# Halving a V projection and reordering transposes in the head loop of a transformer block

**Profile.** One profiled execution on the slowest core, in us unless ns is written; L12 is line 12 of the kernel. 1 busy time (PEld: TensorE's weight loads), 2 busy tenths in 40 slices (PEclk: granted clock), 3 DMA queues, 4 the chain that ended last, 5 costly groups with the idle time before them and its releaser, 6 DMA issues.

```text
span 980.9 us, 29745 instructions
## 1 busy us (share of the span) xinstructions
PE 946.8 (97%) x12770; PEld 750.2 (76%) x12770; DVE 808.0 (82%) x928; ACT 629.0 (64%) x1171; POOL 435.4 (44%) x408
## 2 busy tenths in 40 slices
PE   7999999999999999999999999989999999999997
PEld 5677777777777777777777777756778889888886
DVE  4689999999988899999999999998769888454433
ACT  4767767777787677767777677886555455343322
POOL 5116655565444356855566544542332365500000
PEclk9999999999999999999999999999999999999999
DMA  8696466367353747736564564872110011100000
GB/s 184 179 195 158 110 119 148 81 143 163 73 127 80 168 94 146 152 73 136 119 131 110 109 136 89 174 188 50 46 43 1 1 34 42 34 1 23 22 22 22
DMA packets 178115, 96.28 MB, mean 98 GB/s; under 512 B 141120, under 2 KB 158016, under 8 KB 177600
## 3 DMA queue, kind: packets, MB, share of 16 engines
q1 hardware_dynamic: 177984, 94.38, 43.1%
HBM read 56.60 MB, written 12.58 MB: 71 GB/s over the span
## 4 chain that ended last, share of the span: by engine, by line
PE 50%; issue 20%; POOL 16%; DVE 8%; ACT 4%; DMA 1%; SPq 1%; POOLq 0%; DVEq 0%; ACTq 0%
PE W L683 11%; PE SC L763 9%; PE SC L654 6%; PE W L773 5%; POOL X L508 4%; POOL QKT L454 4%; PE W L620 4%; PE W L940 3%; PE SC L751 3%; POOL OTF L496 2%; PE W L710 2%; PE W L630 2%; DVE nmax L1277 2%; POOL QKT L451 2%; DVE PR L1282 1%
## 5 line engine op out<-in xcount | busy, mean ns | idle before, releaser
L1026 ACT ACTIVATE PR<-SC,nmax 128x1024 f32<-128x1024 f32 x256 | 285.6, 1115 | 149.1 <-DVE nmax L1277 148.7
L1277 DVE TENSOR_REDUCE nmax<-SC 128x1 f32<-128x1024 f32 x256 | 303.3, 1208 | 34.7 <-PE SC L654 32.2
L1282 DVE STREAM_TRANSPOSE PR<-PR 128x1024 f32<-128x1024 f32 x256 | 303.9, 1221 | 4.5 <-ACT PR L1026 0.6
L683 PE MATMUL W<-PR,V 32*64 32x256 f32 x8192 | 239.3, 379 | 5.3 <-ACT VST L1006 2.0
L683 PEld LDWEIGHTS W<-PR,V 32*64 32x64 f32 x8192 | 195.8, 132 | 44.8 <-issue 28.2
L508 POOL TENSOR_TENSOR X<-f_raw,X 128x512 f32<-128x512 f32 x128 | 161.6, 1291 | 146.5 <-ACT f_raw L1054 146.5
L654 PE MATMUL SC<-QKT 64*128 64x512 f32 x768 | 221.4, 416 | 3.2 <-ACT PR L1026 3.1
L654 PE MATMUL SC<-QKS 64*128 64x512 f32 x768 | 220.5, 416 | 2.2 <-ACT PR L1026 2.1
L654 PEld LDWEIGHTS SC<-QKT 64*128 64x128 f32 x768 | 130.8, 185 | 34.4 <-ACT PR L1026 12.4
L654 PEld LDWEIGHTS SC<-QKS 64*128 64x128 f32 x768 | 130.6, 185 | 32.7 <-ACT PR L1026 13.4
L496 POOL TENSOR_TENSOR OTF<-OTF 128x512 f32<-128x512 f32 x28 | 36.0, 1284 | 170.0 <-ACT OTF L1042 170.0
(11 more groups left out here) (140 smaller groups left out, 1623.3 us busy)
## 6 DMA issues: line engine op xcount, KB each, us to landing
V<-scratch_v SPq DMA_DIRECT2D x128, 256.0 KB, 4.9
QKS<-QKT SPq DMA_DIRECT2D x96, 256.0 KB, 4.1
scratch_v<-VST SPq DMA_DIRECT2D x32, 256.0 KB, 3.6
wo<-in_L_xattn_sa_wo_dram SPq DMA_DIRECT2D x64, 64.0 KB, 3.6
f_raw<-in_L_xattn_ff_w_dram SPq DMA_DIRECT2D x12, 256.0 KB, 2.9
X<-in_x_dram SPq DMA_DIRECT2D x4, 512.0 KB, 4.8
w_raw<-in_L_xattn_sa_wk_dram SPq DMA_DIRECT2D x16, 128.0 KB, 4.9
w_raw<-in_L_xattn_sa_wq_dram SPq DMA_DIRECT2D x16, 128.0 KB, 3.9
```

What stands on the lines that cost most here:

```text
L683: last = mm(W[cols, a, on:on + 2 * P], V4[s][rows, blk, :], PR[rows, NT * s:NT * s + NT, Q * blk:Q * blk + Q], start=(blk < 2), stop=(blk ...
L1026: nc.scalar.activation(PR[:, NT * s + t, :], SC[t % 2][:, :], ACT.Exp, bias=nmax[:, t % 4:t % 4 + 1], accum_out=den[:, s, t:t + 1]).then_i ...
L1277: V.tensor_reduce(nmax[:, t % 4:t % 4 + 1], SC[t % 2][:, :], AX, ALU.max, negate=True).then_inc(d_max, 1)
L1282: V.transpose(tile, tile).then_inc(d_tr, 1)
```

**Starting point.**

- median of 3 runs: 983.62 us (982.76 to 984.42)
- the profiled execution: 982.76 us, span 980.9 us
- PE busy: 946.8 us (97%)
- DVE busy: 808.0 us (82%)
- ACT busy: 629.0 us (64%)
- POOL busy: 435.4 us (44%)
- row maxima on DVE, L1277, 256: 303.3 us, mean 1208 ns
- transposes on DVE, L1282, 256: 303.9 us, mean 1221 ns
- exponentials on ACT, L1026, 256: 285.6 us, mean 1115 ns
- attend on PE, L683, 8192: 239.3 us

**Task.**

```python
h = _layernorm(x, ln1_g, ln1_b)
q = (h @ wq).reshape(B, S, N_HEADS, D_HEAD)
k = (h @ wk).reshape(B, S, N_HEADS, D_HEAD)
v = (h @ wv).reshape(B, S, N_HEADS, D_HEAD)
attn = softmax(einsum('bihd,bjhd->bhij', q, k) * D_HEAD ** -0.5)
x = einsum('bhij,bjhd->bihd', attn, v).reshape(B, S, D_ATTN) @ wo + bo + x
```

**Patch.** For heads above 1 the V projection of two row tiles, which stood whole behind the scores of tile 0, is split: its first row tile stays there, its second is computed behind the scores of tile 1. On DVE the transpose of tile 6 moves from the next head's tile 0 to tile 7 of its own head, behind that tile's maximum; the transpose of tile 0 moves from tile 2 to tile 1. ACT, GpSimd and the transfers keep their program order.

```diff
-            def project_v(u, i, bank):
-                if i == 0:
+            def project_v(u, i, bank, parts=(0, 1)):
+                if i == 0 and 0 in parts:
                     pe.wait_ge(p_wv, u + 1)
-                for j in range(2):
+                for j in parts:
...
-                last.then_inc(s_v, 1)
+                if 1 in parts:
+                    last.then_inc(s_v, 1)
...
-                    if h < 2 and (h, t) in V_AT:
+                    if (h, t) in V_AT:
                         u, i, bank = V_AT[h, t]
-                        pe.wait_ge(d_qkv, t + 1 if h == 0 else NQ + 2)
-                        project_v(u, i, W[:, bank, :])
+                        if h == 0:
+                            pe.wait_ge(d_qkv, t + 1)
+                        elif h == 1:
+                            pe.wait_ge(d_qkv, NQ + 2)
+                        project_v(u, i, W[:, bank, :], (1,) if h > 1 and t == 1 else (0, 1))
...
-                        project_v(u, i, W[:, bank, :])
+                        project_v(u, i, W[:, bank, :], (0,))
...
                     rowmax(h, t)
-
                     if h > 0 and t == 0:
-                        if h > 1:
-                            turn(h - 1, NT - 2)
                         turn(h - 1, NT - 1)
-                    if h > 0 and t == 2:
-                        turn(h, 0)
...
-                    if t > 0 and not (t in (1, 3) and h > 0 or t in (5, 6) and summing or t == 7 and 0 < h < HS - 1):
+                    if t > 0 and not (t == 3 and h > 0 or t in (5, 6) and summing):
                         turn(*divmod(NT * h + t - 1, NT))
```

**Outcome.** Change in run time: +0.98%.

The changed kernel takes 993.18 us (median of 4 runs, 992.31 to 995.50); the kernel before, run beside it, 984.02 us (982.76 to 985.35). The ratio is 1.0098, with an interval of 1.0079 to 1.0118: slower by about 9.2 us.

A forecast was written before the change was run, and what follows sets the result against it. It took TensorE and VectorE as both nearly full (20.19 and 19.27 of 20.34 us a head), with attend's start deciding. A loss of 0.45 us in 26 heads, 11.7, added to 983.6 gave 995.3 us, range 982 to 999.

The forecast's parts named there:

- The main cause: DVE, tile 7 to next tile 0: tile 6's transpose, about 1.18 us, moves tile 0's maximum's end from 431.78 to near 432.97.
- The delay of the exponential: ScalarE, tile 0: the exponential starts near 433.01 instead of 432.51, 0.50 us later; attend up to 0.50 later.
- nothing is won back: Rest of the head: held by PE; time DVE saves at the end is spent waiting for attend's second burst.
- What holds attend: Attend's start on PE: the matmuls wait for the V eviction that frees their bank, ending at 434.69; attend starts at 434.83.
- The split V projection: PE, tile 1: half the V projection, about 0.7 us, moves behind the scores; they come earlier, but DVE doesn't want that.
- the number of heads: Whole kernel: 0.45 us for each of 26 heads, 11.7 us in all.
- The way to the other side: Tiles 1 and 2: about 0.3 us a head less PE waiting, exponential's delay absorbed, about 977 us; chance of faster 0.14.
- the earlier scores and the spread transposes: In the faster case, scores' earlier start and transposes over tiles 7, 0, 1, 2 save about 0.3 us a head.

**Why the prediction was right, and which terms were mis-sized.**

The forecast was a slowdown from 983.6 to 995.3 us, by 11.7. Measured were 993.18 us against 984.02 beside it: 9.2 us slower. The direction and the main cause held, the size was 2.5 us too large, and some steps on the way were off.

- **The main cause** was named: on DVE the transpose of tile 6 moved ahead of the next head's tile-0 maximum and delayed that tile's exponential, and with it the start of attend by 0.43 us in every steady head. That move alone, made in the kernel before, gave 995.73 us (ratio 1.012, interval 1.010 to 1.014) with steady heads of 20.77 to 20.80 us, as long as those of the full change (20.77), against 20.34 before. With the transpose put back in the changed kernel, it took 987.89 us (ratio 1.0032) and 20.48 us a head.
- **The delay of the exponential** was put at 0.50 us and at 0.45 for the sum. The exponential moved from 3.08 to 3.52 us behind the start of tile 7's maximum, so by 0.44. Before, tile 0's maximum ended at 431.78 in the head that was read and its exponential started at 432.51, behind ScalarE's other work, which hid the first 0.73 us of a delay; a transpose's step of 1.16 us goes 0.43 past that.
- **That nothing is won back** later in the head held. Seven kernels took 14.94 us, within 0.04, from attend's start to the next start of tile 7's maximum. With the transposes of tiles 6 and 7 both ahead of tile 0's maximum, the exponential was 1.81 us late and heads at full clock took 22.14 us, 1.80 more. DVE's idle time, 1.07 us of a head before, absorbed nothing: nearly all of it lies behind attend's start, as waits for attend (0.57 us) and for tile 7's scores (0.35 us).
- **What holds attend** was told too simply, as the V eviction alone, and the row of the page that this was read from doesn't show it: the 2.0 us that it puts down to the eviction are two waits outside the steady heads. In the kernel before the eviction does end 0.14 us ahead of attend. But with ScalarE's copies reordered so that it ended 0.35 us earlier in the changed kernel, attend started only 0.10 earlier, 0.33 us behind the last scores of tile 2, which wait for the same exponential. This didn't alter the sum, since both hang on it.
- **The split V projection** was put at nothing: it would only bring scores earlier that DVE doesn't want. Alone it costs 0.15 us a steady head, and the kernel takes 986.26 us (ratio 1.0026, interval 1.0013 to 1.0039). In the full change this doesn't add to the rest: with and without the split, attend starts 5.83 us behind tile 7's maximum once the transpose has moved, since PE waits for the exponential anyway. Two things in the split can cost the time. The V eviction has to wait for the later half and ends 0.12 us later; and PE changes between two shapes of work twice more, which comes last by 0.06 us. The page "TensorEngine Tiling (Array Packing)" of the Trainium skill, section Key Properties, says that changing the tiling mode drains TensorE. The traces fit that: in a run of scores one pair follows another in 0.23 or 0.24 us, but behind a V projection the second pair takes 0.34, and attend starts 0.32 behind the last pair.
- **The term that was mis-sized** is the number of heads. It was 26 heads at 0.45, 11.7 us. A head is counted here from one row-sum reciprocal to the next. Of heads 1 to 26, 20 grew by 0.40 to 0.54 us and head 6 by 0.94; heads 9, 14 and 26 grew by 0.03 us at most, and heads 12 and 13, where the attention output takes another path, became 0.35 and 0.36 us shorter. Together that is 9.3 us, close to the measured difference of 9.2. The two profiled executions differ by 13.2 us: besides the 9.3, the changed kernel was 1.75 us late ahead of head 1 and lost 2.2 us in the last five heads, mainly 1.37 and 1.15 us in heads 27 and 29. In head 29 PE waited 1.01 us inside attend, which the trace before doesn't have. No run here explains these parts.
- **Why five heads differ** can be read from the traces. In heads 9 and 26 DVE was busy for 21.36 of 21.42 us and for 21.29 of 21.35 before: it also makes layer-norm statistics there, so its own work sets the length, and moving one transpose within it cost nothing (with two moved ahead of the maximum head 9 took 24.24 us). In heads 13 and 14 attend waited 0.98 us for the V eviction before (at 308.19 and 333.13 us); with the split no attend waits for it. The split alone shortens heads 12 and 13 by 0.66 and 0.63 us and lengthens head 14 by 0.24; the transpose alone lengthens the three by 0.22, 0.29 and 0.99. So the transpose alone fell back by 11.1 us over heads 1 to 26, near the forecast's 11.7, and came out 2.5 us slower than the full change.
- **The way to the other side**, that attend was held by the scores of tile 2 and would absorb the delay, had half a truth: in the changed kernel those scores do stand within 0.1 us of holding it, but they wait for the delayed exponential themselves. And the earlier scores and the spread transposes won nothing behind it: from attend's start to tile 7's maximum the head took 14.94 us before and after.

**What to carry to other kernels.**

Two engines busy for about 95% or more of a repeating stretch don't make every delay costly, nor does 5% of idle time make one free; what counts is whether the slack lies ahead of the wait that closes the loop. Before moving work ahead of an instruction, find how long its consumer is busy with other things (0.7 us here), and compare it with the step of the moved work (1.16 us). In two heads where VectorE's own work filled the whole stretch, the same move cost nothing: look for stretches of another kind before multiplying a cost by their number. When the parts of a change are made one by one, their costs needn't add up: 0.15 us and 0.44 us a head gave 0.43 together, as both were spent in the same wait.

**What the runs showed of the hardware.**

A wait of PE can cost more than its length. With the transposes of tiles 6 and 7 both ahead of tile 0's maximum, in one execution, PE stood idle for about 1.6 us in each steady head. In 23 of 31 heads the granted clock had a mean of 0.93 or 0.94. In the one shown it fell from 1.00 to 0.50, from 2.4 to 1.2 GHz, during the next burst:

```profile
463.00:464.00 1.00, 0.62 (x6) 0.48 (x6) 0.33 (x2) 1.00 (x4) 1.00 (x1) 1.00 0.82 164
464.00:465.00 1.00, 0.91 (x28) 0.58 (x32) 0.58 (x1) 1.00 (x2) 0.92 (x3) 1.00 0.89 296
465.00:466.00 1.00, 1.00 (x32) 0.90 (x24) 1.00 (x2) 0.72 (x3) 1.00 (x2) 0.52 0.81 289
466.00:467.00 1.00, 1.00 (x29) 0.89 (x21) 1.00 (x2) 0.88 (x2) 0.92 (x3) 0.50 0.21 51
...
469.00:470.00 1.00, 1.00 (x34) 0.62 (x20) 0.04 (x1) 0.00 (x0) 0.00 (x0) 1.00 0.00 0
```

Each row is 1 us; busy times are of PE, its weight loads, DVE, ScalarE and GpSimd, then the granted clock. The clock fell when PE was already at work again, and a burst that takes 3.71 us at full clock took 5.40. The wait alone doesn't decide it: one head with the same wait of 1.62 us (it ended at 534.86) kept the granted clock at 1.00 throughout, and what set it apart stays open. The kernel before shows the same once: PE waited 1.84 us up to 659.17, and from 661 to 664 us the granted clock was 0.50. The section "HAM oscillation" of the Trainium skill's page "TensorE: Matmul & The Clock Gate" tells of a matmul kernel whose waits between bursts put TensorE back to half rate again and again. This run agrees in kind, with 1.69 us a head, though its waits of 1.62 us are shorter than the DMA waits of about 3 to 5 us there. With the transpose of tile 6 alone moved, PE's idle time ahead of the scores of tile 2 was 0.24 us, and the clock stayed at 1.00 in the steady heads.
